# A reordered second half of a decoder layer's batch loop: key products, casts and last attention products first, output products and value blocks behind them; stores of the preparation split over two queues

### What does this kernel compute?

```python
proj = einsum('btd,od->bto', x, W_in)          # gate, value_raw, (dt, k) per head
value = silu(dw_bias + causal_conv4(value_raw))
dt = clip(softplus(params[..., 0] + dt_bias), 1e-4, 0.1); kd = 0.5 * sigmoid(params[..., 1])
Bz, Bx, Cz, Cx = normalised(value @ W_bc.T)    # 32 heads x 32 states each
def step(z, s):                                # over 512 tokens
    S = 1 / (1 + dt * k + dt * dt * A)
    z = S * (z - dt * A * s + dt * Bz * u)
    s = s + dt * z + dt * Bx * u
    y = Cz . z + Cx . s
y = (y + skip * value) * silu(gate)
x = layernorm(x + y @ W_out.T)
```

### What was edited?

In the second half of a batch the cast `fb` of the second unit goes ahead of `chunk_inputs(3)`, and `u_blocks(0)` behind `kt(4)` and the cast of the next keys. The two products for the next batch's values (`head_product`) go ahead of `kt(7)`, and `outputs(0, 0..3)` and `u_blocks(1)` go from ahead of `attend(6)`, `kt(7)` and `attend(7)` to behind `chunk_inputs(7)`. ScalarE's and VectorE's lists follow. Early steps of the next recurrence move from ahead of the chain to behind it. In the preparation the first batch's coefficients are stored and loaded first, in two parts; the stores of batches 2 and 3 are issued by ScalarE's queue, the others by SyncE's; the scaling of the coefficients goes ahead of the activations of the values.

```diff
-    act += kt(3) + ub(0)
-    act += kt(4) + [("ut", 1)]
+    act += kt(3)
+    act += kt(4) + ub(0) + [("ut", 1)]
     act += kt(5) + [("gate", 0), ("gate", 1)]
-    act += kt(6) + ub(1)
-    act += kt(7) + HEAD
+    act += kt(6)
+    act += HEAD + kt(7) + ub(1)
...
+        def store_rows(queue, b, k, u, done):
+            queue.wait_ge(dt_steps, (DT_STEPS - 4, DT_STEPS)[k])
+            for s in range(UG):
...
+                queue.dma_start(
+                    scr_coef[first_row:first_row + 4, :].rearrange("h (t s c) -> h t s c", s=UG, c=NC)[:, :, s, :],
+                    by_step((wide_d, wide_c)[k][row:row + 4, :])).then_inc(done, 16)
...
+                store_rows(sp, 0, 0, 0, first_rows[0])
+                store_rows(sp, 0, 1, 0, first_rows[0])
+                sp.wait_ge(first_rows[0], 16 * 2 * UG)
+                load_coef(sp, 0, 0)
...
+                store_rows(sp, 0, 0, 1, first_rows[1])
+                store_rows(sp, 0, 1, 1, first_rows[1])
...
+                sp.wait_ge(first_rows[1], 16 * 2 * UG)
+                load_coef(sp, 0, 1)
+                for k in range(2):
+                    for u in range(U):
+                        store_rows(sp, 1, k, u, scratch)
...
                 for i in range(2):
                     head_drain(act, first, i)
+                act.wait_ge(prep_dve, 6)
+                scale_coef(act, 0)
                 head_silu_steps(act)
                 head_silu(act)
-                act.wait_ge(prep_dve, 6)
-                scale_coef(act, 0)
+                for b in range(2, B):
+                    for k in range(2):
+                        for u in range(U):
+                            store_rows(act, b, k, u, other_rows)
                 scale_coef(act, 1)
...
                     attend(3)
+                    channel_cast(("fb", 1), 0)
                     chunk_inputs(3)
-                    u_blocks(0)
 
                     kt(4, 0)
-                    channel_cast(("fb", 1), 0)
                     kt(4, 1)
                     rn_cast(5, BZ, 0)
+                    rn_cast(5, BZ, 1)
+                    u_blocks(0)
                     u_turn(1)
-                    rn_cast(5, BZ, 1)
...
                     kt_and_cast(6)
-                    outputs(0, 0)
-                    outputs(0, 1)
                     attend(6)
                     chunk_inputs(6)
-                    u_blocks(1)
-
-                    kt(7, 0)
-                    kt(7, 1)
-                    outputs(0, 2)
-                    outputs(0, 3)
+
                     pe.wait_ge(next_loaded, 16)
                     head_product(pe, a_at, 0, x_next)
                     head_product(pe, a_at, 1, x_next)
+                    kt(7, 0)
+                    kt(7, 1)
                     attend(7)
                     chunk_inputs(7)
                     channel_cast(("fy", 0), 64)
                     channel_cast(("fy", 1), 64)
+                    outputs(0, 0)
...
+                    outputs(0, 3)
+                    u_blocks(1)
...
                     drain_keys(6)
-                    for b_ in range(NC // SPREAD):
-                        spread(0, b_)
+                    spread(0, 0)
+                    spread(0, 1)
                     drain_dx(6)
-                    own_blocks(1)
-
-                    own_values(7)
-                    drain_keys(7)
+
                     act.wait_ge(main_steps, MAIN_STEPS * (UG + 3))
                     head_drain(act, a_at, 0)
                     head_drain(act, a_at, 1)
+                    own_values(7)
+                    drain_keys(7)
                     scale_coef(act, 0)
+                    spread(0, 2)
                     drain_dx(7)
+                    spread(0, 3)
+                    own_blocks(1)
...
-                            beside(g)
+                            if g > UG:
+                                beside(g)
...
                     mask(G - 1)
-                    dve.wait_ge(y_done, NC // SPREAD)
-                    next_unit(dve, 3)
...
-                    next_unit(dve, 4)
+                    next_unit(dve, 6)
```

More of the change, by code:

```diff
@@ L317, in build @@
         scratch = sig("scratch")
+        first_rows = [sig("first_rows0"), sig("first_rows1")]
+        first_wk = sig("first_wk")
+        other_rows = sig("other_rows")
         coef_loaded = [sig("coef_loaded0"), sig("coef_loaded1")]
@@ L534, in build @@
         first = {key: i for i, key in enumerate(HEAD)}
+        def store_rows(queue, b, k, u, done):
+            queue.wait_ge(dt_steps, (DT_STEPS - 4, DT_STEPS)[k])
+            for s in range(UG):
+                row = 32 * b + 16 * u + 4 * s
+                first_row = 16 * b + (2 * k + u) * 4
+                queue.dma_start(
+                    scr_coef[first_row:first_row + 4, :].rearrange("h (t s c) -> h t s c", s=UG, c=NC)[:, :, s, :],
+                    by_step((wide_d, wide_c)[k][row:row + 4, :])).then_inc(done, 16)
         with nc.Block() as block:
@@ L556, in _ @@
                 sp.dma_start(A_f, A_rows).then_inc(consts_in, 16)
+                store_rows(sp, 0, 0, 0, first_rows[0])
+                store_rows(sp, 0, 1, 0, first_rows[0])
+                sp.wait_ge(first_rows[0], 16 * 2 * UG)
+                load_coef(sp, 0, 0)
+                sp.dma_start(scr_wk[0:32, :], wide_k[0:32, :]).then_inc(first_wk, 16)
+                sp.dma_start(scr_wk[32:64, :], wide_q[0:32, :]).then_inc(first_wk, 16)
+                sp.dma_start(scr_ext[0:32, :], dt_ext[0:32, :]).then_inc(first_wk, 16)
+                store_rows(sp, 0, 0, 1, first_rows[1])
+                store_rows(sp, 0, 1, 1, first_rows[1])
+                sp.wait_ge(first_wk, 48)
+                load_wk(sp, 0)
+                load_factors(sp, 0)
+                load_last(sp, 0)
+                sp.wait_ge(first_rows[1], 16 * 2 * UG)
[3 more added lines that the diff above has]
+                        store_rows(sp, 1, k, u, scratch)
+                for b in range(1, B):
+                    rows = slice(32 * b, 32 * b + 32)
+                    sp.dma_start(scr_wk[64 * b:64 * b + 32, :], wide_k[rows, :]).then_inc(scratch, 16)
+                    sp.dma_start(scr_wk[64 * b + 32:64 * b + 64, :], wide_q[rows, :]).then_inc(scratch, 16)
+                    sp.dma_start(scr_ext[rows, :], dt_ext[rows, :]).then_inc(scratch, 16)
                 sp.dma_start(scr_coef[B * 16:B * 16 + 16, :].rearrange("r (a t) -> (r a) t", a=8),
@@ L561, in _ @@
                 sp.dma_start(scr_ext[B * 32:B * 32 + 32, T:T + NC], xT[0:32, B * T:B * T + NC]).then_inc(scratch, 16)
[L562 to L581, removed]
                 sp.wait_ge(consts_in, n_in)
-                sp.wait_ge(dt_steps, DT_STEPS)
-                load_coef(sp, 0, 1)
-                sp.wait_ge(scratch, 16 * (4 + 19 * B))
+                sp.wait_ge(scratch, 16 * (4 * UG + 3 * (B - 1) + 4))
+                sp.wait_ge(other_rows, 16 * 4 * UG * (B - 2))
                 sp.wait_ge(wk_loaded, 16)
@@ L654, in _ @@
             def _(act):
-                act.wait_ge(consts_in, n_in)
-                act.activation(neg_a[:, :], a_in, ACT.Exp).then_inc(prep_act, 1)
-                act.activation(A_f, A_f, ACT.Exp).then_inc(prep_act, 1)
                 act.wait_ge(dt_full, 1)
@@ L661, in _ @@
                 act.activation(by_step(sig_k), by_chunk(P[3][:, :]), ACT.Sigmoid).then_inc(dt_drained, 1)
+                act.wait_ge(consts_in, n_in)
+                act.activation(neg_a[:, :], a_in, ACT.Exp).then_inc(prep_act, 1)
+                act.activation(A_f, A_f, ACT.Exp).then_inc(prep_act, 1)
                 for i in range(2):
                     head_drain(act, first, i)
+                act.wait_ge(prep_dve, 6)
+                scale_coef(act, 0)
                 head_silu_steps(act)
                 head_silu(act)
-                act.wait_ge(prep_dve, 6)
-                scale_coef(act, 0)
+                for b in range(2, B):
+                    for k in range(2):
+                        for u in range(U):
+                            store_rows(act, b, k, u, other_rows)
                 scale_coef(act, 1)
@@ L879, in _ @@
                     bc(19)
+                    channel_cast(("fb", 0), 0)
                     kt(0, 0)
                     kt(0, 1)
-                    channel_cast(("fb", 0), 0)
                     rn_cast(1, BZ, 0)
@@ L911, in _ @@
                     bc(31)
+                    norm_sums(7)
                     attend(2)
-                    norm_sums(7)
                     chunk_inputs(2)
@@ L960, in _ @@
                     channel_cast(("fy", 1), 64)
+                    outputs(0, 0)
+                    outputs(0, 1)
+                    outputs(0, 2)
+                    outputs(0, 3)
+                    u_blocks(1)
                     def keys():
@@ L1123, in _ @@
                     drain_dx(3)
+                    drain_keys(4)
                     own_blocks(0)
-                    drain_keys(4)
                     drain_u(1)
```

### What did one profiled run look like?

One profiled execution on the slowest core, in us unless ns is written; L12 is line 12 of the kernel. 1 busy time (PEld: TensorE's weight loads), 2 busy tenths in 40 slices (PEclk: granted clock), 3 DMA queues, 4 the chain that ended last, 5 costly groups with the idle time before them and its releaser, 6 DMA issues. The chain is left out here.

```text
span 1458.4 us, 41175 instructions
## 1 busy us (share of the span) xinstructions
PE 1072.1 (74%) x17956; PEld 647.4 (44%) x17956; DVE 950.2 (65%) x2337; ACT 548.4 (38%) x1101; POOL 38.7 (3%) x93
## 2 busy tenths in 40 slices
PE   1019895875888887677696988577586989487587
PEld 0003453554553354455463345355453345355455
DVE  4547644858687474485786564495877764475877
ACT  2115441253434533245333544143432544134342
POOL 0000000000100000000100000000010000000010
PEclk7558996575696988565596999566587899666579
DMA  3441103000401100300501110300311100300040
GB/s 92 87 97 57 31 17 81 3 7 19 134 6 56 59 17 16 67 7 3 151 1 47 58 31 18 66 8 3 118 35 47 44 30 18 80 3 7 14 139 8
DMA packets 37955, 65.09 MB, mean 45 GB/s; under 512 B 19585, under 2 KB 27266, under 8 KB 34050
## 3 DMA queue, kind: packets, MB, share of 16 engines
q1 hardware_dynamic: 37762, 62.32, 15.8%
HBM read 59.93 MB, written 2.70 MB: 43 GB/s over the span
## 5 line engine op out<-in xcount | busy, mean ns | idle before, releaser
L823 PE MATMUL bank<-NT,kappa_sb 32*32 32x32 f32 x8192 | 131.2, 230 | 61.9 <-issue 47.2
L823 PEld LDWEIGHTS bank<-NT,kappa_sb 32*32 32x32 f32 x8192 | 123.3, 145 | 84.9 <-issue 60.6
L708 PE MATMUL bank<-dX_sb,wsel_sb 64*128 64x512 f32 x64 | 56.0, 1067 | 125.8 <-PEq L670 90.8
L722 PE MATMUL bank<-vP,wbc_sb 128*128 128x512 f32 x256 | 148.3, 663 | 0.0
L723 PE MATMUL bank<-vP,wbc_sb 128*128 128x512 f32 x256 | 137.2, 619 | 0.0
L504 DVE TENSOR_TENSOR NT<-NT,prod 128x256 f32<-128x256 f32 x279 | 118.3, 424 | 6.7
L496 DVE TENSOR_TENSOR prod<-NT,coef 128x256 f32<-128x256 f32 x279 | 117.8, 422 | 5.6 <-PEq L675 1.3
L799 PE MATMUL bank<-eye_sb,kappa_sb 128*32 128x128 f32 x2048 | 89.5, 333 | 8.8 <-DVE kappa_sb L1304 6.4
L799 PEld LDWEIGHTS bank<-eye_sb,kappa_sb 128*32 128x32 f32 x2048 | 72.5, 152 | 41.1 <-issue 27.9
L708 PEld LDWEIGHTS bank<-dX_sb,wsel_sb 64*128 64x128 f32 x64 | 19.4, 311 | 157.5 <-issue 142.1
L1547 ACT ACTIVATE room<-bank,um_sb 128x512 f32<-128x512 f32 x68 | 46.7, 686 | 112.8 <-PE bank L1475 112.7
(11 more groups left out here) (212 smaller groups left out, 1867.5 us busy)
## 6 DMA issues: line engine op xcount, KB each, us to landing
coef<-scr_coef SPq DMA_DIRECT2D x80, 256.0 KB, 7.8
wbc_sb<-in_Wbc SPq DMA_DIRECT2D x32, 512.0 KB, 3.6
NT<-in_fc1T SPq DMA_DIRECT2D x8, 1024.0 KB, 6.2
NT<-in_fc2T SPq DMA_DIRECT2D x4, 896.0 KB, 8.7
vP<-in_xT SPq DMA_DIRECT2D x8, 256.0 KB, 2.9
NT<-in_xT SPq DMA_DIRECT2D x1, 1024.0 KB, 4.9
scr_coef<-NT SPq DMA_DIRECT2D x64, 8.0 KB
xres<-in_x SPq DMA_DIRECT2D x4, 256.0 KB, 3.1
```

The source lines that it names most:

```text
L708: pe.matmul(P[k % 2][:, :], weights, moving, start=True, stop=True).then_inc(a_full, 1)
L722: pe.matmul(o[:, :], wbc_sb[:, slot, c, 0, :], vP[:, 0, :], start=True, stop=False)
L823: last = pe.matmul(o[r, ch * L:ch * L + L], kappa[r, :], q[r, :], start=(j == 0), stop=(j == 1))
```

### How fast was the old version?

| | us |
|---|---|
| time, median of 3 runs (1455.95 to 1463.76) | 1458.08 |
| the profiled execution: time; span | 1460.07; 1458.4 |
| TensorE busy; VectorE busy; ScalarE busy | 1072.1; 950.2; 548.4 |
| preparation: issue of the first `load_coef`; its scaling on ScalarE | from 41.07; from 52.85 |
| preparation: recurrence on VectorE | 55.50 to 84.26 |
| preparation: one group of 16 strided stores, issue on SyncE | 11.03 |
| first batch: first product of the loop | 104.31 |

### What was expected?

Bounds: the preparation's end waits for the second half of the coefficients; in a batch's second half TensorE's program order holds VectorE up. 1458 - 19 (preparation) - 36 (batches) = 1403 us, 1380 to 1430 at 8 in 10.

### Faster or slower?

Run time went down by 5.2%.

The changed kernel takes 1382.93 us (median of 4 runs, 1377.2 to 1390.94) against 1457.32 us before. The ratio is 0.9478, 95% interval 0.9436 to 0.9521: 5.2%, or 76 us of 1457.32 by the ratio; the medians differ by 74.4 us. The profiled execution took 1390.94 us, the longest of the four, with a span of 1389.3 us.

What follows compares the result with a forecast made beforehand.

Steps and rivals of the forecast that it cites:

- the forecast's two savings: Loop starts near 85 instead of 104.31 us, about -19 us once; batches gain net 9 us, four times 36 us.
- Preparation: Before the loop: eight stores, not sixteen, precede the first load; second load some 30 us sooner; about -19 us, once.
- The early chain: Batch's second half: outputs (5.9 us, then about 2) and value blocks (6.5 us) leave its path; starts some 13 us sooner.
- What is given back: Behind the chain: value blocks, with ScalarE's 4.4 us, and two recurrence steps (1.8 us) before last gating; net gain 9 us.
- The step that failed: Batch's second half: the `fb` cast, for which VectorE waited 10.01 us, gives some 2 us more.
- The slower side: Moved work lands fully behind the chain, 14 us a batch, issue stalls eat the gain: 1495 us; slower by over 0.5% 0.03.

### Why was the prediction right in direction and range, and 20 us too high?

The forecast was 1403 us, 1380 to 1430, faster; the kernel takes 1382.9 us.

**The main cause.** The new order took TensorE's waits for VectorE out of the batches, and the new preparation lets the loop start 25.0 us sooner. TensorE works some 1067 us in four batches before and after; its idle time there fell from 288.1 us (1354.1 - 1066.0) to 242.6 (1310.0 - 1067.4), and its waits for VectorE from 76.4 to 36.9 us, 14.6 of that for the queries and 8.5 for a bank that VectorE freed late. With the new preparation alone these waits are 72.5 us, with the moved outputs, value blocks and value products added 64.1, so most of them went with the early casts and norm sums. Adding the parts one after another to the kernel before, each kernel measured, gives ratios of 0.9835 (new preparation), 0.9713 (with the moved outputs, value blocks and value products, the first unit's early cast and the later recurrence steps) and 0.9478 (with the second unit's early cast, the later value blocks of the first unit and the early norm sums too): 24, 18 and 34 us of 1457.3. Such shares hold for this order of adding: the middle part is worth 18 us when it is added second, and its new lists on TensorE and ScalarE are worth 8 us when they alone are taken out of the whole. Of the forecast's two savings, 19 us once and 36 us in the batches, measured are 24 and 52.

**Preparation: right mechanism, one term short.** The forecast took 19 us off by loading the second half of the coefficients earlier and sharing the stores between two queues; the loop began at 79.33 instead of 104.31 us. The missed term is that the exponential of the step widths no longer waits for constants it doesn't use: it starts at 9.49 instead of 18.02 us, the first stores at 18.73 instead of 27.26. With that wait alone put back, the loop began at 87.30 us, 8.0 us later. Against it, the stores on ScalarE's queue took 27.6 us from first to last, not 22; they began early enough to end at 71.5 us, where the forecast had 79. The new preparation by itself made a ratio of 0.9835, which is the forecast of a saving made once, with no effect on the batches.

**The early chain: seen, and mis-sized.** The forecast said that the outputs and value blocks leave the way to the second unit's chain, which starts 13 us sooner, with 2 us from the cast. It started 21.9 us sooner (mean of four batches). But with that stretch put back alone, the chain started 11.6 us later and the last gating only 0.3 us, and the kernel took 1391.3 us, 8 us more than the changed one in four batches (the intervals overlap). The start of the chain was the wrong place to count.

**What is given back: right in kind, too small.** The forecast gave back about 6 us a batch (15 gained, 9 net); 12.5 of the 21.9 us were lost between the chain's start and the last gating (9.4 left). That 9.4 is close to the forecast's 9 is luck: what was gained and what was given back were both too small, by about as much. The moved work takes TensorE 15.1 us (285.04 to 300.13), and the cross attention's keys and values stand behind it. From the end of the values (339.0 before, 303.4 after) to the output projection (349.44, 314.27) the kernel needs 10.4 and 10.9 us, as before: ScalarE's state blocks and activations for the second unit, and the outputs on them. ScalarE, too, came to them late: it had idled 12.53 us for the first of the moved value blocks. So the end of the mixer follows TensorE's list, and VectorE, which the forecast took for the limit there, idles 11.20 us.

**The step that failed** is the one that gave the early cast only some 2 us a batch, as a wait of VectorE's, and left the norm sums out. The norm sums of group 7, moved ahead of group 2's attention products, start the second unit's inverse norms 4.9 us sooner; the cast and the later value blocks bring the queries of group 4 forward by another 10 us. With both put back the kernel lost 34 us (ratio 0.9713 against 0.9478), 8.5 us a batch. Put back one at a time they cost 10 and 15 us by the ratios (0.9547 and 0.9581). So the parts don't add up; that either one alone leaves TensorE other work with which to cover part of the lost lead would explain it, but no run shows this by itself.

**The slower side did not come.** The forecast's way to 1495 us was that the moved work lands in full behind the chain while issue stalls eat what was freed ahead. The moved work did land behind it, almost in full, but the waits removed earlier in the batch were kept: the next batch starts 11.0 us sooner. The stalls that the profile gives as "issue" fell from 98.9 to 83.6 us in the attention's products and the chunk inputs, but over the whole loop only from 139.9 to 137.2: they ate nothing and gave next to nothing.

**Not settled:** the changed kernel's times spread by 13.7 us between runs. The single parts, put back alone, cost 8 to 15 us, which is about as much, and of the three intervals only that of the second unit's cast and value blocks ([0.953, 0.9632]) lies clear of the changed kernel's. The steps of 24, 18 and 34 us are clear of their intervals. That TensorE's list sets the pace is shown against the second unit's chain; for the rest of the batch it is read from its waits, and VectorE and ScalarE wait for TensorE as well.

### What carries over to other kernels?

Where one engine is busy for some four fifths of the loop (1067 of 1354 us), list that engine's own waits first and ask of every move which of them it shortens; a chain on another engine that starts 20 us sooner is worth only what the limiting engine then does sooner. Work moved behind a chain is paid where it lands: look at what stands behind it in the same list. Parts of an order put back one at a time (8, 10 and 15 us here) can cost much less than the order as a whole (52), so add them up from the kernel before as well. In a preparation, check what each engine's first wait covers: one that also covered data not needed yet put the loop's begin off by 8 us here.

### What did the runs show of the hardware?

- The time of the changed kernel went with the granted clock of TensorE: its four runs had mean clocks of 0.768, 0.770, 0.774 and 0.777 and took 1390.94, 1385.87, 1380.0 and 1377.2 us. Each mean is made of stretches at 1.2 and at 2.4 GHz; the four batches of the profiled execution have 0.79, 0.76, 0.79 and 0.77 and took 323.9, 330.7, 327.9 and 327.5 us. The kernel whose loop began 8 us later made that up in its batches (322.7 us each against 327.5, at a mean of 0.777 over the run against 0.768). That the clock is the cause is not shown: with the new preparation alone, two runs at 0.762 took 1429.47 and 1423.0 us. The Trainium skill, page "TensorE: Matmul & The Clock Gate", section "What's actually happening", says of the slow stretch at a kernel's begin that it is "run-variable"; here the clock differs from batch to batch of one execution.
- Most "issue" stalls stand at the same places in TensorE's list whatever work stands there. Counted in matmuls and weight loads from the kernel's start, the idle times of over 0.9 us in the first batch's mixer, in which neither ran, end at number 942, 1197, 1960, 2723, 3486, 3741, 4247, 4502, 5263, 5771, 6026, 6282, 7302 and 7557 before; after, twelve of these numbers come again within two, and the three others are 2977, 6791 and 7299. The distances are close to multiples of 255. So a new order changes which work stands at such a point, and their sum hardly moved (139.9 and 137.2 us); what TensorE waits for there no run shows.
- Two queues that issue strided stores at once were hardly slower each. A store took mostly 0.64 us of issue on SyncE before, 0.65 on ScalarE's queue while SyncE stored nothing, and about 0.70 while both did. A group of 16 took SyncE 11.03 us before and 14.86 after, but 3.43 us of that is one store at 56.55, when one of ScalarE's took 3.30; SyncE alone had such a store, too (3.66 us at 36.05, before ScalarE's first at 43.83). What the long ones wait for is not shown. The Trainium skill, page "DMA: Bandwidth & Descriptors", section "Issuing engines are not separate DMA queues", says that transfers run on the same 16 engines whichever engine starts them. No run here puts the stores back on one queue, so what the second queue brought is not shown.
